# A two-block vision tower on one core: bias and class token added by VectorE, first layer norm on ScalarE, second router woven between halves of the output projection

## The chip, the cores and the metric

One core of a Trainium2 chip runs the whole network in one launch. The time is device microseconds, the median over runs of the kernel. A run of the profiler gives the span (first to last instruction) and one row for every instruction. Engines: PE is TensorE, PEld its weight loads, DVE VectorE, ACT ScalarE, POOL GpSimd, SP the queue that issues most DMAs.

## The reference

Input: 32 images of 3x64x64. All arithmetic is float32.

```
h = patches(x) @ W.T + b                     # 16 patches of 768 values per image, D = 128
h = concat(cls_tok, h)                       # 17 tokens per image, 544 tokens
h = h + retention(layernorm(h))              # 8 heads of 16, decay mask, group norm, SiLU gate, w2
h = h + moe0(layernorm(h))                   # 2 shared + 8 routed experts (top 2), hidden 512, GELU
h = h + attention(layernorm(h))              # 8 heads of 64, head-mixing th1 before and th2 after softmax, w_out
x = layernorm(h)
p, i = top_k(softmax(x @ Wg), 2)             # 32 experts, capacity 43 per expert
h = h + sum over the two: p * (relu(x @ W1[i] + b1[i]) @ W2[i] + b2[i])
```

Layer norm is (h - mean) / sqrt(var + 1e-5), with no scale of its own.

## The kernel before

The 544 tokens lie in five groups of 119 rows (the last has 68), seven images to a group; `rows(g)` and `cols(g)` give a group's rows and columns. Each engine has one instruction list written by hand in `build`, and semaphores (`wait_ge`, `then_inc`) order the lists among each other. An engine works strictly in the order of its list, so a wait holds up all that stands behind it.

**Front.** SP loads `patch_w`, the six chunks of `patchesT`, `ident`, `w_proj` and further constants. POOL clears tiles and issues five small loads (L516 to L520), then computes the five values `ln_rstd = (var + eps)^-0.5` (`rstd(0)`, L525), and only then issues `before`, `ones`, `room_base` and clears `probs` (L560). PE multiplies six chunks by `patch_w` for every group (L1361 to L1370); a seventh matmul of two rows (`embed_ind`, `embed_rows`) adds the bias or the class token and signals `embed_done`. DVE copies the sum to `h` (`embedded`, L885), and `layernorm(0, ...)` (L869) runs the statistics, the aggregate, the variance and the normalised `xn` (L866), piece by piece over the groups. PE turns `xn` (`turn_tokens(0)`, L1340, with two fillers behind each but the last), ACT copies it to `xT` (`turn_out(0)`, L613), and PE multiplies `xT` by `w_score` (L1385). Before that ACT waits for `w_proj`, writes `w_neg` (L616) and the two halves of `w_score` (L618, L619). A filler is a bf16 matmul of 512 columns whose result is not used.

**Second attention.** PE makes keys per head (`keys`), the scores (`dots(b)`, four batches of eight images; banks of `DOTS_BANK`) and the weighted tokens (`held(b)`, into banks 4 to 7). `folded(half)` makes the combined value and output weights, which ACT copies to `w_f` (`folded_out`). DVE does the softmax: `shifted(b)`, then, after ACT's exponents, `softmaxed(b)`. ACT copies the weighted tiles to `heldT` (`held_to`, two per batch). `project(g)` (L1676) sums eight heads for group g and signals `proj1_done`.

**Third norm and second router, group by group.** DVE adds the projection to h (`attended`), takes statistics, and `normalised3(g)` writes `xm`; its reciprocal root comes from POOL (`rstd(3)`) for groups 0 and 1 and from ACT (`deviation3`) and a DVE reciprocal for the others. PE turns `xm` (`router_turn`), ACT copies (`router_out`), PE makes the logits (`router_logits`), DVE picks and marks the top two (`pick2`, `mark2`), PE ranks the slots (`slot_ranks`), DVE writes `slot` (`place2`), POOL scatters two rows per token to DRAM (`scatter2`, L587). PE's order in it (L1743 to L1776):

```
held(0); wait wf_out 2; held(1); project(0); held(2); project(1); held(3); router_turn(0); fill(1, 3)
router_logits(0); project(2); slot_ranks(0); router_turn(1); fill(1, 3); router_logits(1); project(3); ...
```

**Second experts.** After `fill(FILLS, 6)` PE takes 16 pairs of experts: turns a loaded tile (`pair_turned`, L1788; the tiles are loaded in three pieces after the last scatter, `PIECES`), up, ReLU on ACT (L824), down; DVE adds the bias (L1301), and POOL scatters each pair's rows (`spread_rows2`, L595). The rows come back and are added to h.

Of the kernel before, what the change touches and what calls it, by code (L numbers as in the profile page):

```python
# [11 lines left out]
ALU = mybir.AluOpType  # L12
# [37 lines left out]
DOTS_BANK = (0, 1, 4, 5)  # L50
# [12 lines left out]
FILLS = 32  # L63
# [15 lines left out]
def build(nc, dram, out):  # L79
    with ExitStack() as ctx:  # L80
# [6 lines left out]
        def sem(name):  # L87
            return ctx.enter_context(nc.semaphore(name))
# [90 lines left out]
        with ExitStack() as retention:  # L179
            patchesT = sb_in(retention, "patchesT", [128, KC, T])  # L180
            patch_w = sb_in(retention, "patch_w", [128, KC, D])
            w_proj = sb_in(retention, "w_proj", [128, 4, 128])
            w_neg = sb_in(retention, "w_neg", [128, 128])
            w_score = sb_in(retention, "w_score", [128, 2, 128])
            w_vg = sb_in(retention, "w_vg", [128, 3 * D])
            w_ret_out = sb_in(retention, "w_ret_out", [128, D])
            gn_scale = sb_in(retention, "gn_scale", [GT, D])
            gn_bias = sb_in(retention, "gn_bias", [GT, D])
            decay = sb_in(retention, "decay", [GT, 4, 2, GT])
            kT = sb_in(retention, "kT", [128, 2, T])  # L190
# [16 lines left out]
            embed_ind = sb_in(retention, "embed_ind", [2, GT])  # L207
            embed_rows = sb_in(retention, "embed_rows", [2, D])
# [11 lines left out]
        with ExitStack() as attention1:  # L220
# [10 lines left out]
        small = ["patch_w", "embed_ind", "embed_rows", "ident", "w_proj", "w_vg", "w_ret_out",  # L231
# [6 lines left out]
                    ("embed_rows", "embed_ind"), ("gn_scale", "gn_bias"))  # L238
# [16 lines left out]
        rstd_ready = sem("rstd_ready")  # L255
        stats_ready = sem("stats_ready")
# [239 lines left out]
        def _(pool):  # L496
# [20 lines left out]
            load("embed_ind", embed_ind[:], dram["embed_ind"])  # L517
# [10 lines left out]
            pool.wait_ge(zeroed, 1)  # L528
            rstd(0)
# [78 lines left out]
        def _(act):  # L608
# [5 lines left out]

            here(act, "w_proj")
# [171 lines left out]
            for grp in range(2, GRPS):  # L787
                held_to(grp)
# [18 lines left out]
            second_copy(2, 3)  # L807
            deviation3(4)
            router_out(3)
# [31 lines left out]
        def _(dve):  # L841
# [21 lines left out]
            def normalise(nth, g):  # L863
                width = D if nth == 0 else D - 1
                dve.wait_ge(rstd_ready, max(nth - 1, 0) * G + g + 1)
# [3 lines left out]
            def layernorm(nth, join):  # L869

                for t in range(G + 4):
                    if t < G:
                        join(t).then_inc(h_joined, 1)
                    for late, piece in ((1, stats), (2, aggregate), (3, variance), (4, normalise)):
                        if 0 <= t - late < G:
                            piece(nth, t - late)
# [6 lines left out]
            def embedded(g):  # L883
                dve.wait_ge(embed_done, g + 1)
                return nc.vector.tensor_copy(h[0:rows(g), g, :], ps[0:rows(g), g, 0:D])  # L885

            layernorm(0, embedded)


# [296 lines left out]
            def normalised3(g):  # L1186

                n = rows(g)
                if g < BY_POW:
                    dve.wait_ge(rstd_ready, 2 * G + g + 1)  # L1190
# [43 lines left out]
            variance(3, 0)  # L1234
            attended(1)
            normalised3(0)
# [9 lines left out]
            mark2(1)  # L1246
            attended(3)
            normalised3(2)
            aggregate(3, 3)
            place2(1)  # L1250
            pick2(2)
            mark2(2)
            attended(4)
            normalised3(3)
            aggregate(3, 4)
            place2(2)
# [71 lines left out]
        def _(pe):  # L1328
# [32 lines left out]
            for c in range(KC - 1):  # L1361
# [3 lines left out]
            here(pe, "embed_ind", "embed_rows")  # L1365
            pe.wait_ge(patches_loaded[KC - 1], 16)
            for g in range(G):
                n = rows(g)
                mm(ps[0:n, g, 0:D], patchesT[:, KC - 1, cols(g)], patch_w[:, KC - 1, :], False, False)
                mm(ps[0:n, g, 0:D], embed_ind[:, 0:n], embed_rows[:], False, True).then_inc(embed_done, 1)  # L1370
# [305 lines left out]
            def project(g):  # L1676
                n = rows(g)
                pe.wait_ge(held_out, -(-IMGS * (g + 1) // PER) if g < LAST else GRPS)
                if g >= 1:
                    pe.wait_ge(h_joined, 3 * G + g)  # L1680
                for hh in range(H):
                    last = mm(ps[0:n, OUT_BANK, 0:D], heldT[:, hh, cols(g)], w_f[:, hh, :], hh == 0, hh == H - 1)
                last.then_inc(proj1_done, 1)
# [79 lines left out]
            fill(1, 3)  # L1763
            router_logits(2)
            project(4)
            slot_ranks(2)
            router_turn(3)
            fill(1, 3)
# [50 lines left out]
def lay_out(i):  # L1819
# [9 lines left out]
    a["embed_rows"] = np.stack([i["L0_tok_b"], i["cls_tok"].reshape(D)])  # L1829
    is_cls = (np.arange(GT) % S == 0)  # L1830
    a["embed_ind"] = np.stack([~is_cls, is_cls]).astype(f)
# [83 lines left out]
```

## Time and profile before

| | us |
|---|---|
| median of 3 runs (lowest, highest) | 214.84 (214.46, 215.52) |
| the profiled execution's own time | 214.55 |
| its span | 212.3 |
| PE, DVE, ACT, POOL busy | 177.5, 101.7, 73.1, 79.6 |
| mean granted TensorE clock, share of 2.4 GHz | 0.903 |

What follows is worked out on the time axis of the span. The profiled execution ran 2.25 us longer than its span and 0.29 us less than the median. PE is busy for 84% of the span, but busy time is an average over stages: the rows at the end of this part show at which places another engine or a transfer ended a wait.

### The profile page before, as it was taken

The numbers are of one execution on the slowest core, as the hardware profiler recorded it, in microseconds if no ns is written. First come the engines' busy times: TensorE is split into PE (matmuls) and PEld (weight loads), VectorE is DVE, ScalarE is ACT, GpSimd is POOL, SyncE is SP. The second block draws the span as 40 slices with busy tenths as digits, with TensorE's granted clock in tenths as the row PEclk, the third lists the DMA queues.
The fourth block names the chain that finished last, engine by engine and source line by source line (L and its number), as shares of the span: only waits on it lengthen the run. The fifth ranks groups of instructions, "written<-read, shape, count | busy, mean of one in ns | idle before, by whom it ended". The sixth has DMA issues, their size and how long they took to land.

```text
span 212.3 us, 3836 instructions
## 1 busy us (share of the span) xinstructions
PE 177.5 (84%) x1347; PEld 133.5 (63%) x1351; DVE 101.7 (48%) x373; ACT 73.1 (34%) x219; POOL 79.6 (37%) x104
## 2 busy tenths in 40 slices
PE   6995799998899699999999889959687968986700
PEld 2972555876777499999869476438574435754400
DVE  0048366978546116884214726636356622332204
ACT  2002151654335355566710275165313102332200
POOL 8009123500677016887510400001155801655710
PEclk9999589998558999999999999999999995898755
DMA  6949989990021319992131159980001145111132
GB/s 192 293 157 356 329 282 320 347 394 18 25 51 33 87 34 256 297 376 100 37 100 33 35 146 364 411 176 14 3 24 36 46 94 66 43 32 32 46 106 73
DMA packets 18956, 31.12 MB, mean 147 GB/s; under 512 B 4838, under 2 KB 12517, under 8 KB 18554
## 3 DMA queue, kind: packets, MB, share of 16 engines
q1 hardware_dynamic: 15552, 27.15, 40.2%
q0 software_dynamic: 2784, 3.31, 6.0%
q10 hardware_dynamic: 602, 0.42, 0.7%
q8 instruction: 11, 0.18, 0.4%
q14 instruction: 7, 0.06, 0.1%
HBM read 23.52 MB, written 7.40 MB: 146 GB/s over the span
## 4 chain that ended last, share of the span: by engine, by line
PE 53%; POOL 12%; issue 12%; DMA 9%; DVE 7%; ACT 3%; another core or an unknown queue 1%; SPq 1%; ACTq 0%; POOLq 0%; DVEq 0%
PE ps L1330 50%; POOL rooms L587 5%; POOL rooms L549 4%; DMA xb<-rooms 3%; POOL o_rows L595 2%; DVE xn L866 2%; POOL ln_rstd L525 2%; DMA patchesT<-in_patchesT 2%; DMA rooms<-xm,slot 1%; DMA rooms<-xm,room 1%; DMA o_tok<-o_rows 1%; PE ps L1788 1%; DMA o_rows<-o_sb,result_row 1%; ACT hid L824 1%
## 5 line engine op out<-in xcount | busy, mean ns | idle before, releaser
L556 POOL DMA_INDIRECT o_rows<-o_sb,result_row x16 | 21.0, 1312 | 17.9 <-DVE o_sb L1073 14.9
L525 POOL TENSOR_TENSOR ln_rstd<-ln_var,minus_half 119x1 f32<-119x1 f32 x12 | 6.8, 571 | 48.5 <-DVE ln_var L860 48.2
L728 ACT ACTIVATE hid_b<-ps,w_ring 128x128 f32<-128x128 f32 x64 | 18.3, 369 | 14.9 <-PE ps L1330 14.1
L595 POOL DMA_INDIRECT o_rows<-o_sb,result_row x16 | 15.1, 944 | 18.0 <-DVE o_sb L1301 13.8
L549 POOL DMA_INDIRECT rooms<-xm,room x10 | 11.4, 1145 | 15.7 <-issue 15.7
L1330 PE MATMUL ps<-w_ring,hid_b 128*128 128x128 f32 x128 | 17.0, 276 | 0.3 <-ACT hid_b L728 0.3
L1330 PE MATMUL ps<-xbT,w_ring 128*128 128x128 f32 x128 | 16.9, 275 | 0.0
L824 ACT ACTIVATE hid<-ps,moe_b 128x64 f32<-128x64 f32 x32 | 8.3, 311 | 24.2 <-PE ps L1330 19.8
L1330 PEld LDWEIGHTS ps<-w_ring,hid_b 128*128 128x128 f32 x128 | 15.6, 192 | 0.5 <-ACT hid_b L728 0.5
L1330 PEld LDWEIGHTS ps<-xbT,w_ring 128*128 128x128 f32 x128 | 15.6, 192 | 0.0
L1330 PE MATMUL ps<-filler 128*128 128x512 bf16 x51 | 14.2, 409 | 1.6 <-DVE filler L878 1.5
L587 POOL DMA_INDIRECT rooms<-xm,slot x10 | 11.0, 1097 | 9.5 <-DVE slot L1222 7.4
L1330 PE MATMUL ps<-x2T,m 128*128 128x128 f32 x64 | 13.0, 338 | 1.7 <-DVE x2T L1296 1.0
L1330 PEld LDWEIGHTS ps<-x2T,m 128*128 128x128 f32 x64 | 11.5, 251 | 2.8 <-DVE x2T L1296 1.6
L905 DVE TENSOR_TENSOR sd<-ps,decay 119x476 f32<-119x476 f32 (+1 forms) x20 | 10.8, 603 | 3.4 <-PE ps L1330 3.2
L1301 DVE TENSOR_TENSOR o_sb<-ps,moe_b 128x128 f32<-128x128 f32 x16 | 4.6, 290 | 15.2 <-PE ps L1330 12.2
L1073 DVE TENSOR_TENSOR o_sb<-ps,b_all 128x128 f32<-128x128 f32 x16 | 4.7, 292 | 15.0 <-PE ps L1330 12.3
L1330 PE MATMUL ps<-xT,w_s 128*128 128x272 f32 x32 | 10.9, 503 | 0.0
L613 ACT COPY xT<-ps 128x119 f32<-128x119 f32 (+1 forms) x15 | 3.6, 252 | 20.9 <-PE ps L1340 14.5
L1330 PE MATMUL ps<-w_f,heldT 128*119 128x128 f32 (+1 forms) x80 | 9.9, 277 | 0.0
L1330 PEld LDWEIGHTS ps<-filler 128*128 128x128 bf16 x55 | 5.8, 112 | 6.1 <-DVE filler L878 1.5
L1330 PE MATMUL ps<-patch_w,patchesT 128*119 128x128 f32 (+1 forms) x60 | 9.1, 311 | 0.5 <-DMA patchesT<-in_patchesT 0.5
(209 smaller groups left out, 361.2 us busy)
## 6 DMA issues: line engine op xcount, KB each, us to landing
w_ring<-in_w_routed SPq DMA_DIRECT2D x16, 514.0 KB, 6.3
m<-in_m SPq DMA_DIRECT2D x2, 2048.0 KB, 12.8
rooms<-zeros SPq DMA_DIRECT2D x8, 330.0 KB, 5.6
patchesT<-in_patchesT SPq DMA_DIRECT2D x6, 272.0 KB, 4.8
xb<-rooms SPq DMA_DIRECT2D x16, 66.0 KB
w_s<-in_w_s SPq DMA_DIRECT2D x2, 512.0 KB, 6.1
moe_b<-in_moe_b SPq DMA_DIRECT2D x2, 512.0 KB, 16.8
rooms<-zeros SPq DMA_DIRECT2D x1, 792.0 KB, 6.8
```

The source lines that it names most:

```text
L525: nc.gpsimd.tensor_tensor(ln_rstd[:, g:g + 1], ln_var[:, g:g + 1], minus_half[:], ALU.pow).then_inc(rstd_ready, 1)
L549: nc.gpsimd.indirect_dma_start(rooms[:], bass.IndirectOffsetOnAxis(ap=room[0:n, g, k:k + 1], axis=0), xm[0:n, g, k, :], None).then_inc(sca ...
L556: nc.gpsimd.indirect_dma_start(o_rows[:], bass.IndirectOffsetOnAxis(ap=result_row[:, b:b + 1], axis=0), o_sb[:, b, :], None).then_inc(o_sc ...
L587: nc.gpsimd.indirect_dma_start(rooms2[:], bass.IndirectOffsetOnAxis(ap=slot[0:n, g, k:k + 1], axis=0), xm[0:n, g, k, :], None).then_inc(sc ...
L595: nc.gpsimd.indirect_dma_start(o_rows[:], bass.IndirectOffsetOnAxis(ap=result_row2[0:past_, j:j + 1], axis=0), o2_sb[0:past_, j, :], None) ...
L728: nc.scalar.activation(hid_b[:, b % RING, c, :], ps[:, b % 2, c * BS:(c + 1) * BS], ACT.Gelu, bias=w_ring[:, b % WRING, FF + c:FF + c + 1] ...
L824: nc.scalar.activation(hid2[:, e, :], ps[:, 2 + j % 2, at:at + ROOM], ACT.Relu, bias=moe_b1[:, e:e + 1]).then_inc(hid2_ready, 1)
L866: nc.vector.tensor_scalar(xn[:, g, 0:width], h[:, g, 0:width], mv[:, g, 0:1], ln_rstd[:, g:g + 1], ALU.subtract, ALU.mult).then_inc(xn_rea ...
L905: nc.vector.tensor_tensor(sd[0:n, g % 2, r, :, :, 0:n], src, decay[0:n, r, :, 0:n].unsqueeze(2).to_broadcast([n, 2, 2, n]), ALU.mult).then ...
L1073: nc.vector.tensor_tensor(o_sb[:, b, :], ps[:, 4 + b % 2, 0:D], bias, ALU.add).then_inc(block_out, 1)
L1301: nc.vector.tensor_tensor(o2_sb[:, j, :], ps[:, 4 + j % 2, 0:D], moe_b2[:, j, :], ALU.add).then_inc(o2_ready, 1)
L1330: return nc.tensor.matmul(out_, lhsT, rhs, start=first, stop=last)
```

## The change

1. Front: the bias and the class token become a full tile `embed_rows` of 119 x 128 that DVE adds while it reads the sum; the two-row matmuls are gone, and the last two chunks alternate by group. The norm's root, its normalised tile and the order of ACT's list are new: ACT takes the root of the variance (`deviation0`), DVE the reciprocal and `shift0 = -mean * rstd`, ACT writes `xn = rstd * h + shift0` (`normalised0`). ACT's copies of `w_score` stand behind the fourth turned group. POOL no longer computes `rstd(0)`, so its later loads and its clear of `probs` follow at once.
2. Second attention: `held(0)` is taken before `dots(2)`, `held(1)` right after `folded(1)`; the scores of batches 2 and 3 use banks 0 and 1 again.
3. Router: each projection from group 2 on is cut into two halves of four heads, and the router's steps stand between the halves; the single fillers there are gone. DVE normalises a group before it waits for the next projection, and ACT's list follows.
4. `FILLS` goes from 32 to 40.

```diff
-DOTS_BANK = (0, 1, 4, 5)
+DOTS_BANK = (0, 1, 0, 1)
-FILLS = 32
+FILLS = 40
@@ POOL
-            load("embed_ind", embed_ind[:], dram["embed_ind"])
-            pool.wait_ge(zeroed, 1)
-            rstd(0)
@@ ACT
+            def deviation0(g):
+                act.wait_ge(aggr_ready, g + 1)
+                nc.scalar.activation(ln_std[:, g:g + 1], mv[:, g, 1:2], ACT.Sqrt, bias=eps_col[:, 0:1]).then_inc(std0_ready, 1)
+            def normalised0(g):
+                act.wait_ge(shift0_ready, g + 1)
+                nc.scalar.activation(xn[:, g, :], h[:, g, :], ACT.Identity, bias=shift0[:, g:g + 1],
+                                     scale=ln_rstd[:, g:g + 1]).then_inc(xn_ready, 1)
+            act.wait_ge(zeroed, 1)
+            nc.scalar.activation(warm[:], eps_col[0:1, 0:1], ACT.Sqrt)
             here(act, "w_proj")
             nc.scalar.mul(w_neg[:], w_proj[:, 3, :], -1.0).then_inc(proj_negated, 1)
-            act.wait_ge(score_done, 2)
-            nc.scalar.copy(w_score[:, 0, :], ps[:, 7, 0:128]).then_inc(score_out, 1)
-            nc.scalar.mul(w_score[:, 1, :], ps[:, 7, 128:256], -1.0).then_inc(score_out, 1)
-            turn_out(0)
+            deviation0(0); deviation0(1); normalised0(0)
+            deviation0(2); normalised0(1); turn_out(0, (0,))
+            deviation0(3); normalised0(2); turn_out(0, (1,))
+            deviation0(4); normalised0(3); turn_out(0, (2,))
+            normalised0(4); turn_out(0, (3,)); score_weights_out(); turn_out(0, (4,))
...
-            for grp in range(2, GRPS):
+            for grp in range(2, 6):
                 held_to(grp)
             router_out(0)
-            deviation3(2)
+            held_to(6)
+            held_to(7)
             second_copy(0, 3)
             router_out(1)
+            deviation3(2)
             second_copy(1, 3)
+            router_out(2)
             deviation3(3)
-            router_out(2)
...
@@ DVE
-            layernorm(0, embedded)
+            def embedded(g):
+                dve.wait_ge(embed_done, g + 1)
+                nc.vector.tensor_tensor(h[0:rows(g), g, :], ps[0:rows(g), g, 0:D], embed_rows[0:rows(g), :],
+                                        ALU.add).then_inc(h_joined, 1)
+            def root_inverse0(g):
+                dve.wait_ge(std0_ready, g + 1)
+                nc.vector.reciprocal(ln_rstd[:, g:g + 1], ln_std[:, g:g + 1]).then_inc(var_ready, 1)
+            def shift(g):
+                dve.wait_ge(var_ready, g + 1)
+                nc.vector.tensor_scalar(shift0[:, g:g + 1], mv[:, g, 0:1], ln_rstd[:, g:g + 1], -1.0,
+                                        ALU.mult, ALU.mult).then_inc(shift0_ready, 1)
+            here(dve, "embed_rows")
+            for t in range(G + 1):
+                if t < G: embedded(t)
+                if t >= 1: root_inverse0(t - 1)
+                if t < G: stats(0, t)
+                if t >= 1: shift(t - 1)
+                if t < G: aggregate(0, t)
...
             variance(3, 0)
+            normalised3(0)
             attended(1)
-            normalised3(0)
             aggregate(3, 1)
             variance(3, 1)
             pick2(0)
             mark2(0)
+            normalised3(1)
+            place2(0)
             attended(2)
-            normalised3(1)
             aggregate(3, 2)
-            place2(0)
...
@@ PE
-            for c in range(KC - 1):
+            for c in range(KC - 2):
...
+            pe.wait_ge(patches_loaded[KC - 2], 16)
+            embed(KC - 2, 0)
+            embed(KC - 2, 1)
             pe.wait_ge(patches_loaded[KC - 1], 16)
             for g in range(G):
-                mm(ps[0:n, g, 0:D], patchesT[:, KC - 1, cols(g)], patch_w[:, KC - 1, :], False, False)
-                mm(ps[0:n, g, 0:D], embed_ind[:, 0:n], embed_rows[:], False, True).then_inc(embed_done, 1)
+                if g >= 2:
+                    embed(KC - 2, g)
+                embed(KC - 1, g).then_inc(embed_done, 1)
...
+            pe.wait_ge(xq_loaded, 16 * PER)
+            held(0)
+            pe.wait_ge(dots_read, 2)
             dots(2)
             dots(3)
             folded(1)
-            pe.wait_ge(xq_loaded, 16 * PER)
+            held(1)
+            pe.wait_ge(wf_out, 2)
             pe.wait_ge(dots_read, BATCHES)
-            held(0)
-            pe.wait_ge(wf_out, 2)
-            held(1)
-            project(0)
+            project(0, every)
             held(2)
-            project(1)
+            project(1, every)
+            router_turn(0)
             held(3)
-            router_turn(0)
-            fill(1, 3)
             router_logits(0)
-            project(2)
+            project(2, early)
             slot_ranks(0)
             router_turn(1)
-            fill(1, 3)
+            project(2, late)
             router_logits(1)
-            project(3)
+            project(3, early)
...
```

`early` is heads 0 to 3 and `late` heads 4 to 7; `project` waits for its inputs ahead of its first half and signals `proj1_done` behind its last.

## Rows read from the trace of the kernel before

**Rows 1.** Chain of waits, whole span: start us, length us, what.

```profile
18.64 3.44 DVE xn L866
185.30 2.21 another core or an unknown queue
```

**Rows 2.** Timeline, 4 to 28.5: start us, us, engine, line, operation, tiles, [idle before <-releaser].

```profile
11.83 0.47 PE L1330 MATMUL ps<-embed_rows,embed_ind 2*119 2x128 f32 x2
...
12.78 0.31 ACT L616 ACTIVATE w_neg<-w_proj 128x128 f32<-128x128 f32 x1 [10.76 <-DMA w_proj<-in_w_proj]
...
18.56 0.58 POOL L498 DMA_DIRECT2D before<-in_before  x1
...
20.16 1.82 POOL L560 MEMSET probs<- 128x2048 f32 x1
...
22.81 4.00 PE L1330 MATMUL ps<-xT,w_score 128*128 128x272 f32 x8 [0.30 <-ACT xT L613]
...
27.98 0.87 PE L1330 MATMUL ps<-qT,kT 32*119 32x238 f32 x10
```

**Rows 3.** Timeline, 143 to 178: the third norm's pieces.

```profile
152.17 0.29 DVE L852 BATCH_NORM_STATS2 bn<-h 119x6 f32<-119x128 f32 x1
...
152.63 0.17 DVE L856 BATCH_NORM_AGGREGATE mv<-bn 119x2 f32<-119x6 f32 x1
...
152.83 0.29 ACT L793 ACTIVATE ln_std<-mv,eps_col 119x1 f32<-119x1 f32 x1 [3.41 <-DVE mv L856]
...
156.31 0.15 DVE L1193 RECIPROCAL ln_rstd<-ln_std 119x1 f32<-119x1 f32 x1
```

**Rows 4.** Busy time by stretch: A:B length, PE PEld DVE ACT POOL busy, PEclk, DMA share, GB/s.

```profile
21.00:22.00 1.00, 0.00 (x0) 0.00 (x0) 1.00 (x1) 0.00 (x0) 0.99 (x1) 0.53 1.11 283
...
140.00:142.00 2.00, 0.00 (x0) 0.00 (x0) 0.69 (x2) 2.00 (x5) 0.00 (x0) 1.00 0.94 197
...
155.78:159.78 4.00, 3.19 (x26) 2.52 (x26) 2.10 (x12) 0.74 (x3) 2.14 (x3) 1.00 0.12 29
...
174.00:175.00 1.00, 0.72 (x4) 0.49 (x4) 0.54 (x3) 0.00 (x0) 0.00 (x0) 0.83 1.12 256
```

**Rows 5.** Timeline, 118 to 148: keys, folded weights, scores, first projection.

```profile
120.07 0.62 ACT L736 ACTIVATE m_x<-ps 128x512 f32<-128x512 f32 x1
...
120.98 3.90 PE L1330 MATMUL ps<-xT,m_x 128*128 128x272 f32 x16 [0.44 <-ACT xT L613]
...
130.70 3.60 PE L1330 MATMUL ps<-out_mixed,w_t 128*128 128x512 f32 x8
...
134.23 1.15 PE L1330 MATMUL ps<-keysT,xT 128*32 128x136 f32 x32
...
142.03 1.28 ACT L786 ACT_TABLE_LOAD   x1
...
142.74 2.01 PE L1330 MATMUL ps<-w_f,heldT 128*119 128x128 f32 x16
```

**Rows 6.** Timeline, 143 to 178: slots of groups 0 and 2, last scatter.

```profile
152.94 0.22 DVE L1222 TENSOR_REDUCE slot<-place_of 119x2 uint32<-119x64 f32 x1
...
161.06 0.22 DVE L1222 TENSOR_REDUCE slot<-place_of 119x2 uint32<-119x64 f32 x1
...
168.56 1.11 POOL L587 DMA_INDIRECT rooms<-xm,slot  x1 [0.31 <-issue]
```

**Rows 7.** Timeline, 143 to 198: fillers, first pairs, POOL's scatters of them.

```profile
165.25 7.07 PE L1330 MATMUL ps<-filler 128*128 128x512 bf16 x31
...
173.81 0.44 PE L1788 MATMUL ps<-ident,xb 128*128 128x128 f32 x2 [1.50 <-DMA xb<-rooms]
...
176.41 0.47 PE L1788 MATMUL ps<-ident,xb 128*128 128x128 f32 x1 [0.77 <-DMA xb<-rooms]
...
178.99 0.95 POOL L595 DMA_INDIRECT o_rows<-o_sb,result_row  x1 [9.32 <-DVE o_sb L1301]
...
185.00 0.94 POOL L595 DMA_INDIRECT o_rows<-o_sb,result_row  x1 [0.30 <-issue]
```

More of the change, by code:

```diff
@@ L228, in build @@
         o2_sb = sb("o2_sb", [128, PAIRS, D])
-        small = ["patch_w", "embed_ind", "embed_rows", "ident", "w_proj", "w_vg", "w_ret_out",
+        small = ["patch_w", "embed_rows", "ident", "w_proj", "w_vg", "w_ret_out",
                  "gn_scale", "gn_bias", "parity", "decay", "centre_w", "gate_w", "gate_b", "iota", "b1_cols", "b2_all", "sb2_all", "route_c", "room_base", "pair_ids", "spare_row",
@@ L237, in build @@
                     ("before", "ones", "room_base"),
-                    ("embed_rows", "embed_ind"), ("gn_scale", "gn_bias"))
+                    ("gn_scale", "gn_bias"))
         loaded, landed = {}, {}
@@ L864, in normalise @@
                 width = D if nth == 0 else D - 1
-                dve.wait_ge(rstd_ready, max(nth - 1, 0) * G + g + 1)
+                dve.wait_ge(rstd_ready, (nth - 2) * G + g + 1)
                 nc.vector.tensor_scalar(xn[:, g, 0:width], h[:, g, 0:width], mv[:, g, 0:1], ln_rstd[:, g:g + 1],
                                         ALU.subtract, ALU.mult).then_inc(xn_ready, 1)
[L869 to L876, printed above, removed]
             nc.vector.memset(filler[:], 1.0).then_inc(filler_ready, 1)
@@ L884, in embedded @@
                 dve.wait_ge(embed_done, g + 1)
-                return nc.vector.tensor_copy(h[0:rows(g), g, :], ps[0:rows(g), g, 0:D])
-            layernorm(0, embedded)
+                nc.vector.tensor_tensor(h[0:rows(g), g, :], ps[0:rows(g), g, 0:D], embed_rows[0:rows(g), :],
[9 more added lines that the diff above has]
+            for t in range(G + 1):
+                if t < G:
+                    embedded(t)
+                if t >= 1:
+                    root_inverse0(t - 1)
+                if t < G:
+                    stats(0, t)
+                if t >= 1:
+                    shift(t - 1)
+                if t < G:
+                    aggregate(0, t)
             here(dve, "decay", "parity")
@@ L1364, in _, with embed @@
                     mm(ps[0:rows(g), g, 0:D], patchesT[:, c, cols(g)], patch_w[:, c, :], c == 0, False)
[L1365 removed]
+            def embed(c, g):
+                return mm(ps[0:rows(g), g, 0:D], patchesT[:, c, cols(g)], patch_w[:, c, :], False, c == KC - 1)
+            pe.wait_ge(patches_loaded[KC - 2], 16)
+            embed(KC - 2, 0)
+            embed(KC - 2, 1)
             pe.wait_ge(patches_loaded[KC - 1], 16)
             for g in range(G):
[L1368 to L1370 removed]
+                if g >= 2:
+                    embed(KC - 2, g)
+                embed(KC - 1, g).then_inc(embed_done, 1)
             here(pe, "w_proj")
@@ L1674, in held, with project @@
                 last.then_inc(held_done, 1)
-            def project(g):
+            def project(g, heads_of):
                 n = rows(g)
[L1678 to L1681, printed above, removed]
+                if heads_of[0] == 0:
+                    pe.wait_ge(held_out, -(-IMGS * (g + 1) // PER) if g < LAST else GRPS)
+                    if g >= 1:
+                        pe.wait_ge(h_joined, 3 * G + g)
+                for hh in heads_of:
                     last = mm(ps[0:n, OUT_BANK, 0:D], heldT[:, hh, cols(g)], w_f[:, hh, :], hh == 0, hh == H - 1)
-                last.then_inc(proj1_done, 1)
+                if heads_of[-1] == H - 1:
+                    last.then_inc(proj1_done, 1)
             def router_turn(g):
@@ L1742, in _ @@
             folded(1)
-            pe.wait_ge(xq_loaded, 16 * PER)
+            held(1)
+            pe.wait_ge(wf_out, 2)
             pe.wait_ge(dots_read, BATCHES)
-            held(0)
-            pe.wait_ge(wf_out, 2)
-            held(1)
-            project(0)
+            early, late, every = range(0, H // 2), range(H // 2, H), range(H)
+            project(0, every)
             held(2)
-            project(1)
+            project(1, every)
+            router_turn(0)
             held(3)
-            router_turn(0)
-            fill(1, 3)
             router_logits(0)
-            project(2)
+            project(2, early)
             slot_ranks(0)
             router_turn(1)
-            fill(1, 3)
+            project(2, late)
             router_logits(1)
-            project(3)
+            project(3, early)
             slot_ranks(1)
             router_turn(2)
-            fill(1, 3)
+            project(3, late)
             router_logits(2)
-            project(4)
+            project(4, early)
             slot_ranks(2)
             router_turn(3)
-            fill(1, 3)
+            project(4, late)
             router_logits(3)
@@ L1828, in lay_out @@
     a["patch_w"] = i["L0_tok_W"].T.reshape(KC, 128, D).transpose(1, 0, 2)
-    a["embed_rows"] = np.stack([i["L0_tok_b"], i["cls_tok"].reshape(D)])
     is_cls = (np.arange(GT) % S == 0)
-    a["embed_ind"] = np.stack([~is_cls, is_cls]).astype(f)
+    a["embed_rows"] = np.where(is_cls[:, None], i["cls_tok"].reshape(1, D), i["L0_tok_b"][None]).astype(f)
     a["ident"] = np.eye(128, dtype=f)
```

38 lines of the change are left out of this document (30 added, 8 removed).

## The prediction

> **What bounds the kernel now.** I read the chain of waits first, then the timeline of the three stages that the change touches, then the clock by stretch. No one engine bounds the kernel; each stage has its own last wait.
>
> In the front the chain hangs on one DVE instruction: the last normalise starts at 18.64 and takes 3.44 us [rows 1], where a statistics pass over the same 128 columns takes 0.29 [rows 3]. The timeline shows why: POOL issues three loads from 18.56 on and then clears `probs` until 21.98, and DVE ends right behind that, at 22.08 [rows 1, 2]. PE stands idle, its granted clock falls to 1.2 GHz (0.53 in 21 to 22) [rows 4], and the first eight passes on `xT` take 4.00 us from 22.81 on [rows 2]. The same form at 2.4 GHz takes 3.90 us for sixteen [rows 5].
>
> In the attention PE waits from 139.7 to 142.06 for ACT's copy of `w_f` (PE busy 0.00 in 140 to 142) [rows 4], and the first projection starts at 142.74 [rows 5]. Then a group costs 4.06 us: slots of groups 0 and 2 start at 152.94 and 161.06, two groups apart [rows 6]. A 2.0 us projection stands whole between two serial steps of the router. The last scatter ends at 169.67 [rows 6]. The first pairs' tiles land 4.14 us later, at 173.81 [rows 7], after 1.5 us of idle PE behind the fillers; the clock is falling by then (0.83 in 174 to 175) [rows 4], so the first pairs run at 1.2 GHz.
>
> **Front.** The two-row matmuls go (one per group, 0.4 us each) [rows 2]. PE would be through with the embedding near 12.6, three single matmuls after the first of them at 11.83; but that is not what ends the stage, since ACT begins with the wait for `w_proj`, which it got at 12.78 [rows 2]. `embed_rows` grows from 1.0 to 59.5 KB and POOL's later loads (55 KB) come early, all ahead of that transfer: at the 283 GB/s of [rows 4] 0.4 us. `w_neg` then starts at 13.18, and the first root about 0.15 us behind it, at 13.33, ending at 13.62.
>
> From there each group costs one loop through two engines, since DVE waits for the root of a group before it takes the statistics of the next: reciprocal 0.15 (the next instruction starts as it ends), statistics 0.29 and a hop of 0.03, aggregate 0.17 and 0.03, root 0.29 and 0.03 [rows 3]: 0.99. Four loops end the fifth root at 17.6. Its tail: reciprocal and shift 0.18 each, normalise on ACT, PE's turn 0.30 to 0.38, ACT's copy 0.22, four hops of 0.03. The trace has no ACT instruction with both a scale and a bias per row; its nearest are `w_neg` at 0.31 (same 128 columns) [rows 2] and `m_x` at 0.62 (512) [rows 5]. I take 0.37, near the first. Tail 1.4: PE starts on `xT` at 19.0, 3.8 us before 22.81.
>
> The Trainium skill ("ScalarE: Activation LUTs", Rules for kernel authors) would leave adds and multiplies on VectorE, and (What ACT_TABLE_LOAD costs) adds about 93 ns for each per-row operand. By that the normalise is an estimated 0.48 us and the front gains 3.7. I keep 3.8: only the last group's normalise lies on the path.
>
> POOL's three loads (1.6 us) and its clear of `probs` (1.82) [rows 2] now follow `gn_bias`, which is issued by 5, and end near 8.7, before DVE's first norm instruction, so nothing is left for the 3.44 us to wait on. The table for roots is loaded at the start, in cover of the patches. What is late next is DVE's first decay, whose ten small constants are issued by 13.2; by 22 I count on them.
>
> PE no longer stands idle for 2.9 us: turns and fillers fill 0.6 to 0.7 of each loop. If its clock stays at 2.4 GHz, the eight passes take 1.95 instead of 4.00: 2.0 more. Bounds of the front: 1.4 (loops of 1.6 us) to 6.8 (loops of 0.8).
>
> **Attention.** `folded(0)` ends at 134.2 as now. Then `held(0)` 0.75, two scores 1.15 and `folded(1)` 3.45, 0.2 of gaps: PE ends at 139.7 [rows 5]. DVE's scores of batches 2 and 3 come 0.75 later than now, but ACT's exponents no longer stand behind `held_to(0)` at 139.75, so the softmax ends at 141.3 instead of 145.02. ACT copies `w_f` by 140.3, and `project(0)` starts at 140.4, 2.3 us earlier. Behind that copy ACT loads a table (1.28) [rows 5] and copies two weighted tiles (1.12), until 143.0: `held(2)` waits for them, 0.7 us of idle PE, which is the wait that takes the old one's place. `project(1)` ends at 145.7, `router_turn(0)` follows (its tile is ready at 144.6, as it is normalised before the wait for the next projection), and slot 0 is written at 149.0, not 153.16.
>
> **Router.** In one loop of before (155.78 to 159.78) PE is busy 3.19 and DVE 2.10 [rows 4]. The filler of about 0.4 goes, so PE's own 2.8 is the floor of the new loop. What stands above it is the path through DVE, in the new order: from the end of a projection add, statistics and aggregate 0.8 (the add like the statistics) [rows 3], pick and mark 0.75 and normalise 0.6, which is the rest of DVE's 2.10. So the turn starts 2.15 us after a projection ended, and turn (0.3) and second half (1.0) end 1.3 later: 3.45 a group, against 4.06. Slots at 149.0, 152.3, 155.7, and, as no projection is left, 159.2 and 161.4. POOL needs 1.42 per scatter, two a group [rows 6]: from 156.0 on it is never idle for more than 0.7 and ends at 164.8, 4.9 us before 169.67. I take 4.7 for hops that I don't see. Bounds: 2.3 (only the first projection is earlier) and 5.6 (POOL alone from slot 0 on would end at 163.5, less what the landing adds).
>
> **Fillers and pairs.** 31 fillers took 7.07 us, 0.22 each [rows 7]; eight more are 1.8 us. Ranks of group 4 end at 160.9, forty fillers at 169.7; the tiles land at 169.0. The 0.7 us of overrun costs nothing: PE has about 1.3 us of work before the second piece, 2.6 us behind the first [rows 7]. Without idle time ahead, the first pairs run at 2.4 GHz. POOL's first scatter then comes about 0.9 earlier from the landing, and the next four can be 1.24 apart (0.94 and a gap of 0.30 at 185.00) [rows 7] where now the first and the fifth, at 178.99 and 185.00, are 6.01 apart: 0.9 + 1.0, of which I take 1.7. Bounds: -0.8 (the overrun unhidden, no gain of clock) to 2.7. The stall of 2.21 us at 185.30 [rows 1], which no unit of this core released, I leave where it is.
>
> **Sum.** 3.8 + 2.0 + 4.7 + 1.7 = 12.2. From the profiled execution, 214.55, that is 202.35; it lay 0.29 under the median of the runs, so I predict 202.6. What the stages in between do shifts as a whole: they wait for engines, and their transfers (weights, cleared rooms) were issued long before.
>
> **Rivals.**
> 1. *The clock falls all the same.* In 21 to 22 it fell 2.3 us into an idle stretch; in 140 to 142 it stayed at 1.00 through 2.3 us [rows 4]. So short gaps can go either way, and the front's turns leave a third of PE's time open. Without the 2.0: 204.6. Without the pairs' 1.7 too: 206.3.
> 2. *The front's loop through ACT and DVE is the new bound.* Each instruction waits for the other engine; with hops of 0.15 instead of 0.03, or `w_proj` late, a loop is 1.6 us, the front gains 1.4, PE is half idle and its clock falls: 207.0. For it: five engine changes a group where there was one. Against: [rows 3] show hops of 0.03.
> 3. *Root and identity evict each other's table.* The front alternates them, seven switches at 1.28 [rows 5]: 9.0 us into the front, its clock gain gone: 202.6 + 9.0 + 2.0 = 213.6. Against: `m_x`, a multiply on ACT, ran between two exponent stages with no load beside it [rows 5]. The Trainium skill ("ScalarE: Activation LUTs", Table sets: the hidden batching unit) says that identity is in every set, which would make this rival nothing.
> 4. *Slower: the router's stage at 1.2 GHz.* Its four single fillers are gone and every step waits on DVE or ACT. Five projections of 2.0 us would take 4.1 each, by the ratio of 4.00 to 1.95: +10.5, front +2.0, pairs' +1.7: 216.8. It decides from the point where the clock is down for most of 140 to 161. Against: the clock held at 1.00 in 140 to 142 and in 155.78 to 159.78 [rows 4], with more idle time than will be left.
>
> **Chances.** Forecast 0.58 (its own range 200.0 to 204.0), rival 1 0.20, rival 2 0.12, rival 3 0.03, rival 4 0.05, and 0.02 that gains and losses cancel. Range 199.8 to 207.5: the low end has the front at its best loops and the pairs at 2.7, the high end holds rivals 1 and 2. A measurement here tells about 0.5% from no change: faster 0.93, same 0.02, slower 0.05.
>
> **What would show it.** Front: no normalise above 0.6 us; first pass on `xT` near 19.0; clock 1.00 from 15 to 28. Attention: `project(0)` 9.7 us after `folded(0)` starts (before: 12.0). Router: slots 3.4 apart, POOL's scatters nearly without gaps after the third group. End: no idle PE between the last filler and the first turned pair, pairs at 2.4 GHz. Wrong would be: a root that starts well after its aggregate, a table load between roots, `held(2)` waiting more than 1 us, or fillers that end over 1.3 us after the tiles have landed.

## The result and the profile after

The kernel after takes 201.48 us (median of 10 runs, 200.44 to 204.73), the kernel before 214.92 (10 runs, 211.52 to 217.76) on the same chip: ratio 0.946, 95% interval 0.939 to 0.954. The forecast was 202.6. The profiled execution of after took 201.21 us, its span 198.9, its mean granted clock 0.933. Below, a ratio compares a run with runs of the kernel before on its own chip and leaves out executions over 1.5% above the fastest of the same kernel, which leaves two of before beside `x_pool`, `y_pool_late`, `y_front_old` and `y_front_pool`, while the medians hold all. Executions of one kernel lie 4 to 6 us apart here, so I read the parts of a microsecond from distances within a stage. In the fences, rows between the ones shown are left out.

The front, in the timeline of after:

```profile
11.28 2.01 PE L1375 MATMUL ps<-patch_w,patchesT 128*119 128x128 f32 x16 [0.43 <-DMA patchesT<-in_patchesT]
13.11 0.31 ACT L634 ACTIVATE w_neg<-w_proj 128x128 f32<-128x128 f32 x1 [10.65 <-DMA w_proj<-in_w_proj]
13.33 0.28 ACT L617 ACTIVATE ln_std<-mv,eps_col 119x1 f32<-119x1 f32 x1
14.24 0.29 ACT L617 ACTIVATE ln_std<-mv,eps_col 119x1 f32<-119x1 f32 x1 [0.64 <-DVE mv L888]
14.44 0.48 ACT L622 ACTIVATE xn<-h,shift,ln_rstd 119x128 f32<-119x128 f32 x1
...
18.96 2.10 PE L1375 MATMUL ps<-xT,w_score 128*128 128x272 f32 x8 [0.32 <-ACT xT L612]
...
21.97 1.10 PE L1375 MATMUL ps<-qT,kT 32*119 32x238 f32 x16 [0.26 <-DVE qT L940]
```

The 3.44 us normalise of [rows 1] is gone. The roots come 0.93 apart, PE starts on `xT` at 18.96 (22.81 in [rows 2]), and its eight passes take 2.10, not 4.00; the scores (`qT,kT`) start at 21.97, not 27.98. The stretches show PE busy for over 70% of each and the clock at 1.00 throughout; the last two belong to the fillers and the landing of the pairs' tiles (columns as in [rows 4]):

```profile
13.00:16.00 3.00, 2.17 (x14) 1.44 (x14) 1.99 (x15) 2.00 (x7) 0.00 (x0) 1.00 0.67 148
16.00:19.00 3.00, 2.33 (x11) 0.86 (x11) 1.20 (x8) 2.69 (x11) 0.11 (x1) 1.00 0.92 317
19.00:22.00 3.00, 2.74 (x12) 1.82 (x13) 1.64 (x3) 0.81 (x2) 0.00 (x0) 1.00 1.04 403
...
158.00:162.00 4.00, 3.95 (x20) 1.78 (x19) 0.25 (x1) 0.00 (x0) 0.00 (x0) 1.00 0.19 39
162.00:166.00 4.00, 3.10 (x23) 2.19 (x21) 1.51 (x7) 1.04 (x4) 0.00 (x0) 1.00 0.96 173
```

The attention and the router, in the timeline:

```profile
124.77 3.60 PE L1375 MATMUL ps<-out_mixed,w_t 128*128 128x512 f32 x8
...
134.40 1.28 ACT L816 ACT_TABLE_LOAD   x1
134.43 2.01 PE L1375 MATMUL ps<-w_f,heldT 128*119 128x128 f32 x16
137.06 0.75 PE L1375 MATMUL ps<-probsT,xq 32*128 32x136 f32 x16 [0.62 <-ACT heldT L791]
142.45 0.22 DVE L1267 TENSOR_REDUCE slot<-place_of 119x2 uint32<-119x64 f32 x1
145.53 0.22 DVE L1267 TENSOR_REDUCE slot<-place_of 119x2 uint32<-119x64 f32 x1
149.13 0.22 DVE L1267 TENSOR_REDUCE slot<-place_of 119x2 uint32<-119x64 f32 x1
152.17 0.22 DVE L1267 TENSOR_REDUCE slot<-place_of 119x2 uint32<-119x64 f32 x1
154.28 0.22 DVE L1267 TENSOR_REDUCE slot<-place_of 68x2 uint32<-68x64 f32 x1
156.88 1.11 POOL L586 DMA_INDIRECT rooms<-xm,slot  x1 [0.30 <-issue]
```

From the start of `folded(0)` to the first projection it is 9.66 us (12.04 in [rows 5]), to the start of the last scatter 32.11 (37.86 by [rows 5, 6]). The fillers, the landing and the first scatters of results:

```profile
153.78 8.79 PE L1375 MATMUL ps<-filler 128*128 128x512 bf16 x39
162.19 0.16 DVE L1337 TENSOR_TENSOR result_row<-xb,spare_row 128x2 uint32<-128x2 uint32 x1 [3.94 <-DMA xb<-rooms]
162.41 0.38 PE L1842 MATMUL ps<-ident,xb 128*128 128x128 f32 x2
164.41 0.33 PE L1842 MATMUL ps<-ident,xb 128*128 128x128 f32 x1 [0.63 <-DMA xb<-rooms]
166.17 0.95 POOL L594 DMA_INDIRECT o_rows<-o_sb,result_row  x1 [8.18 <-DVE o_sb L1346]
169.93 0.94 POOL L594 DMA_INDIRECT o_rows<-o_sb,result_row  x1 [0.30 <-issue]
```

No idle PE lies ahead of the first pair. POOL's first scatter of results comes 9.29 after the last one of tokens started (10.43 by [rows 6, 7]), its fourth 13.05 (15.19 in before, where it starts at 183.75).

Sum by the two profiles: front and its clock 5.93 (`folded(0)` starts at 124.77; 130.70 in [rows 5]), attention and router 5.75. The spans differ by 13.4 (212.3 to 198.9), which leaves 1.7 for the end; the executions' own times differ by 13.34 (214.55 to 201.21). The forecast had 12.2.

### The profile page after: what moved, and what is told of

Its sections match the earlier page's. It is cut to its first block, busy times and chain, and to the rows that moved or that the text cites. A ratio compares the mean times of both kernels' runs of the same rounds, so it can differ in the third digit from the quotient of the medians.

```text
span 198.9 us, 3829 instructions
## 1 busy us (share of the span) xinstructions
PE 169.0 (85%) x1342; PEld 128.0 (64%) x1345; DVE 98.8 (50%) x373; ACT 76.4 (38%) x230; POOL 76.2 (38%) x98
## 4 chain that ended last, share of the span: by engine, by line
PE 54%; DMA 12%; POOL 12%; issue 10%; DVE 5%; ACT 4%; SPq 3%; ACTq 0%; POOLq 0%; DVEq 0%
PE ps L1375 50%; POOL rooms L586 5%; POOL rooms L548 4%; DMA w_proj<-in_w_proj 4%; DMA xb<-rooms 3%; POOL o_rows L594 2%; PE ps L1842 2%; DMA rooms<-xm,slot 1%; DMA rooms<-xm,room 1%; DMA o_tok<-o_rows 1%; SPq L413 1%; DMA o_rows<-o_sb,result_row 1%; PE ps L1626 1%; SPq L409 1%; ACT ln_std L617 1%
## 5 line engine op out<-in xcount | busy, mean ns | idle before, releaser
L526 POOL TENSOR_TENSOR ln_rstd<-ln_var,minus_half 119x1 f32<-119x1 f32 x7 | 4.0, 570 | 35.9 <-DVE ln_var L892 35.9
L1375 PE MATMUL ps<-filler 128*128 128x512 bf16 x56 | 15.0, 406 | 1.6 <-DVE filler L901 1.5
L1375 PE MATMUL ps<-x2T,m 128*128 128x128 f32 x64 | 11.0, 299 | 0.3 <-DVE x2T L1341 0.3
L1375 PE MATMUL ps<-w_f,heldT 128*119 128x128 f32 (+1 forms) x80 | 10.4, 277 | 0.7 <-DVE h L1227 0.7
L1375 PEld LDWEIGHTS ps<-x2T,m 128*128 128x128 f32 x64 | 10.0, 219 | 1.1 <-issue 0.6
L1375 PE MATMUL ps<-m,hid 128*64 128x128 f32 x64 | 7.5, 315 | 3.5 <-ACT hid L856 3.3
L1375 PEld LDWEIGHTS ps<-w_f,heldT 128*119 128x119 f32 (+1 forms) x80 | 9.3, 176 | 1.2 <-issue 0.8
```

The lines of the kernel that those rows point to most:

```text
L526: nc.gpsimd.tensor_tensor(ln_rstd[:, g:g + 1], ln_var[:, g:g + 1], minus_half[:], ALU.pow).then_inc(rstd_ready, 1)
L1375: return nc.tensor.matmul(out_, lhsT, rhs, start=first, stop=last)
```

## Experiments

### POOL's order in the front

Five kernels ask what ended the front's stall: POOL's work moved, or the norm moved to ACT.

In the kernel before (`x_pool`; `x_memset` moves the clear alone):

```diff
-            pool.wait_ge(zeroed, 1)
-            rstd(0)
             load("before", ...); load("ones", ...); load("room_base", ...)
...
             nc.gpsimd.memset(probs[:], 0.0).then_inc(probs_zero, 1)
+            pool.wait_ge(zeroed, 1)
+            rstd(0)
```

> The kernel before, with one edit: POOL's three loads (before, ones, room_base) and its clear of probs stand ahead of its powers for the first norm. Theory (the last normalise of 3.44 us on DVE was held up by POOL's loads and clear beside it): that normalise takes about 0.35 us, PE starts on xT near 19.7 instead of 22.81 (3.1 earlier), its clock stays at 2.4 GHz and the eight w_score passes take about 2.0 instead of 4.0. In all about 5 us less than before: 209.8. Rival 1 (the clock falls all the same): 3.1 less, 211.8. Rival 2 (the long normalise is not POOL's doing): no change, 214.9, and the normalise stays above 3 us.

> The kernel before with POOL's clear of probs alone moved ahead of its powers; its three loads stay behind them. It tells which of the two held up DVE's last normalise. Theory (both did: DVE waits until POOL is through with what it runs then): the normalise takes 1.6, the time of the three loads, PE starts on xT at about 21. Rival (only the clear, which writes on-chip memory, held it up): normalise 0.35, PE starts near 19.4, as with both moved. Other rival (the issue of the loads alone): still above 3.

In the timeline of `x_pool`, the last normalise and the first passes, and then the first projection:

```profile
18.33 0.35 DVE L866 TENSOR_SCALAR xn<-h,mv,ln_rstd 119x128 f32<-119x128 f32 x1 [0.21 <-POOL ln_rstd L525]
19.32 2.10 PE L1330 MATMUL ps<-xT,w_score 128*128 128x272 f32 x8 [0.31 <-ACT xT L613]
...
22.33 1.10 PE L1330 MATMUL ps<-qT,kT 32*119 32x238 f32 x16 [0.26 <-DVE qT L895]
...
136.76 1.29 PE L1330 MATMUL ps<-probsT,xq 32*128 32x136 f32 x16 [2.38 <-ACT w_f L742]
137.98 3.01 PE L1330 MATMUL ps<-w_f,heldT 128*119 128x128 f32 x16
```

The normalise is short, PE starts 3.49 earlier and the scores 5.65 earlier (22.33): all but 0.36 of what the new front gives, though 0.31 of it is only DVE's first copy, which came earlier in this execution (12.10; 12.41 in before). The time is 211.39 (ratio 0.989, 0.975 to 1.002; the profiled one 210.32), and this interval includes no change, so the gain is shown by the rows of the front and not by the time. The rows show where 1.5 us of it went back: at the end of the old attention's wait for `w_f` the clock fell this time (0.50 from 137 to 140), so the projection behind it started 0.5 later against `folded(0)` than in before and took 3.01, not 2.01.

In the timeline of `x_memset` (212.35; ratio 0.988, 0.982 to 0.995) the normalise runs beside POOL's loads:

```profile
20.07 0.59 POOL L498 DMA_DIRECT2D before<-in_before  x1
20.15 0.35 DVE L866 TENSOR_SCALAR xn<-h,mv,ln_rstd 119x128 f32<-119x128 f32 x1 [0.21 <-POOL ln_rstd L525]
```

So the loads alone did not hold it; the first rival stands for the normalise. PE's start at 22.23 can't be set against the others: the patches came late here, and the clock was 0.50 from 18 to 20.

The kernel after with the two orders of its own front:

```diff
 # y_pool_late, on POOL of the kernel after
+            pool.wait_ge(aggr_ready, 1)
             load("before", before[:], dram["before"])
 # y_front_old: the kernel after with all of the front's edits undone
 # y_front_pool: y_front_old with POOL's order of x_pool
```

> The kernel after with POOL's three loads and its clear of probs held back until the first aggregate of the first norm is there (about 12.8), so that they run beside the new norm's loop. Theory (POOL's work held up a DVE instruction that writes and reads on-chip memory only; of the new loop ACT does the normalise and is not held up, but DVE's statistics and small instructions stand in the loop): one DVE instruction of the loop is held up for about 3 us, PE starts on xT near 22, with the clock fall 201.5 + 3 to 5 = 204.5 to 206.5. Rival (only DVE's two-operand normalise is held up by POOL, statistics and reciprocals are not; moving it to ACT is then what makes the front proof against POOL): at most 0.3 us, 201.5 to 201.8.

> The kernel after with the whole front as before (two-row matmuls, POOL's powers, DVE's normalise, ACT's old list); attention, router and fillers as after. Theory (the parts add up): the front's 3.8 and its clock's 2.0 to 2.2 are lost, 201.5 + 6.0 = 207.5. Rival (part of the front's gain is given back later, for instance because later weights or cleared rooms land at a time of their own): less than 5 us lost, below 206.5, with a stage behind the front that starts earlier against the front's end than in the kernel after.

> The kernel after with the front as before, but with POOL's three loads and its clear of probs ahead of POOL's powers. Theory (most of the front's gain is that POOL does nothing else beside DVE's last normalise; ACT's norm itself is worth little): PE starts on xT near 19.7 where the kernel after has 18.96, clock at 2.4 GHz: 201.5 + 0.8 = 202.3. Rival 1 (ACT's norm carries the gain): above 205. Rival 2 (the clock needs the filled loops of the new front): start near 19.7 but passes of 4 us, 204.4.

In the timeline of `y_pool_late` POOL's clear runs amid the new loop:

```profile
17.65 1.83 POOL L560 MEMSET probs<- 128x2048 f32 x1
17.93 0.48 ACT L623 ACTIVATE xn<-h,shift,ln_rstd 119x128 f32<-119x128 f32 x1
18.06 0.16 DVE L915 RECIPROCAL ln_rstd<-ln_std 119x1 f32<-119x1 f32 x1 [0.19 <-ACT ln_std L618]
18.14 0.28 DVE L885 BATCH_NORM_STATS2 bn<-h 119x6 f32<-119x128 f32 x1
18.33 0.20 DVE L920 TENSOR_SCALAR shift<-mv,ln_rstd 119x1 f32<-119x1 f32 x1
```

None is longer than in after. The theory fell and the rival holds (202.27; ratio 0.945, 0.936 to 0.955): neither ACT's normalise nor DVE's small instructions wait for the clear. So there are two cures, either enough: take POOL's clear away from DVE's normalise, or the normalise away from DVE.

`y_front_old` took 206.15 (0.960, 0.946 to 0.973); its scores start at 26.22, 4.25 later than in after. Here the clock fell only at 23, so the passes took 2.80 and part of the price was spared: from the first pass to the scores it is 4.02, against 5.17 in before and 3.01 in after. The front's clock term depends on the execution, here 1.0 and in before 2.2. `y_front_pool` took 203.80 (0.952, 0.939 to 0.965), between the theory and rival 2; rival 1 fell. Its passes start at 20.50, with the last normalise at 18.40: the clock was 0.50 from 16 to 19, which slowed turns and fillers. Rival 2 is half right: the clock did fall, but in the loop, not in the passes.

### The attention's order

```diff
 # y_held_old (and DOTS_BANK as before)
-            held(0); wait dots_read 2; dots(2); dots(3); folded(1); held(1); wait wf_out 2
+            dots(2); dots(3); folded(1); wait dots_read BATCHES; held(0); wait wf_out 2; held(1)
             project(0, every)
```

> The kernel after with the attention's order as before (scores of batches 2 and 3 and folded(1) ahead of held(0), the wait for w_f ahead of held(1), banks 0, 1, 4, 5); front, halves and fillers as after. Theory (the order gives the 2.3 that the forecast took for it): the first projection starts about 12.0 after folded(0) instead of 9.66, PE has an idle stretch of about 2.3 ahead of it, the loop behind it is as in the kernel after (slots 3.1, 3.6, 3.0, 2.1 apart): 201.5 + 2.3 = 203.8. If the clock falls in that idle stretch, as it did in the run with POOL's loads moved in the kernel before (first projection 3.01 instead of 2.01), 1.0 to 1.5 more: 205.0. Rival (the first slot waits for something else, the softmax of the last batches or the table load, so that most of the 2.3 isn't on the path): slot 0 less than 1 us later against folded(0), 202.2.

In its timeline:

```profile
135.80 0.77 PE L1375 MATMUL ps<-probsT,xq 32*128 32x136 f32 x16 [2.38 <-ACT w_f L772]
136.49 3.61 PE L1375 MATMUL ps<-w_f,heldT 128*119 128x128 f32 x16
145.43 0.22 DVE L1267 TENSOR_REDUCE slot<-place_of 119x2 uint32<-119x64 f32 x1
```

The first projection starts 12.05 after `folded(0)` (124.44), 2.39 later than in after, and slot 0 comes 3.31 later: the other 0.9 is the clock, which fell to 0.50 just behind the wait (1.00 until 136, 0.70 from 136 to 137, 0.50 from 137 on). Slots are 3.08, 3.58, 3.06 and 2.09 apart, as in after. 205.77 (0.968, 0.959 to 0.977): the theory with its clock clause, which said 205.0.

### Halves and fillers

```diff
 # y_whole
-            router_logits(g); project(g + 2, early); slot_ranks(g); router_turn(g + 1); project(g + 2, late)
+            router_logits(g); project(g + 2, every); slot_ranks(g); router_turn(g + 1)
 # y_fill_back, behind the turns of groups 1 to 3
             router_turn(g)
+            fill(1, 3)
             project(g + 1, late)
```

> The kernel after with projections of groups 2 to 4 whole again on PE (DVE's and ACT's new orders, the attention's order and the missing single fillers stay): router_logits(g), project(g+2), slot_ranks(g), router_turn(g+1), router_logits(g+1). Theory (the halves themselves carry the gain: PE stands idle for 0.5 to 0.6 between each turn and its logits, which a half projection covers): slots about 3.9 apart instead of 3.1 to 3.6, the last scatter 1.5 to 2 us later: 201.5 + 1.7 = 203.2. Rival (DVE's order, which normalises a group before it waits for the next projection, and the missing fillers carry it; the path through DVE sets the loop): slots as in the kernel after within 0.2, 201.5 to 201.8.

> The kernel after with one filler back behind the second, third and fourth router turn, ahead of the late half. Theory (the router's loop runs through PE's late half, so each filler lengthens it by what it takes): 0.2 to 0.4 a loop, slots 3.4, 3.9 and 3.0 apart, last scatter 0.5 to 0.8 later: 202.2. Rival (PE has slack in the loop, 0.3 to 0.7 of idle time, and the missing fillers gave nothing): slots as in the kernel after within 0.1, 201.5.

The first and the last slot in the timeline of `y_whole`:

```profile
143.12 0.22 DVE L1267 TENSOR_REDUCE slot<-place_of 119x2 uint32<-119x64 f32 x1
...
155.18 0.22 DVE L1267 TENSOR_REDUCE slot<-place_of 68x2 uint32<-68x64 f32 x1
```

`folded(0)` starts at 124.56 here, so slot 0 comes 0.88 later than in after (its ranks stand behind a whole projection); then 3.31, 3.60, 2.46 and 2.69 follow, and the last scatter starts 0.85 later. Neither theory nor rival: whole projections don't cost 0.5 a loop, which fits a loop set by DVE's path, but the first ranks pay. The time, 203.58 (0.955, 0.946 to 0.964), is near the theory's 203.2 for another reason in part: in this profile the clock also fell ahead of the fillers (see below).

With the fillers back slots are 3.30, 3.73, 3.40 and 2.09 apart and the last scatter starts 0.69 later: the theory. The time does not show it (201.75; 0.943, 0.938 to 0.949), so 0.7 us at this place is within what executions scatter.

### The number of fillers

```diff
 # y_fills32
-FILLS = 40
+FILLS = 32
 # x_fills40, in the kernel before
-FILLS = 32
+FILLS = 40
```

> The kernel after with 32 fillers ahead of the experts instead of 40. The last filler then ends about 160.7 where the first pair's tiles land at 162.2: PE idle for 1.5 us. Theory (those 1.5 us of idle PE take the clock down for the first pairs, as in the kernel before): first pairs at 1.2 GHz, POOL's first scatter of results 0.9 later from the landing and the next four up to 1.0 further apart: 201.5 + 1.7 = 203.2. Rival (the clock holds through 1.5 us of idle time here, and the pairs were slow before for another reason): granted clock 1.00 behind the landing, 201.3 to 201.6.

> The kernel before with 40 fillers instead of 32. The last filler ends about 174.1, where the tiles land at 173.8. Theory (no idle time, so no fall of the clock at the first pairs): granted clock 1.00 for the first pairs, from landing to POOL's first scatter 4.3 instead of 5.2, the first five scatters about 5.0 apart instead of 6.0: 214.9 - 1.7 = 213.2. Rival (the fall has another cause, as the long run of busy work ahead): clock 0.5 to 0.8 there all the same, 214.9.

Timeline of `y_fills32`, the first two pairs, the fourth, and the first result:

```profile
164.56 0.44 PE L1842 MATMUL ps<-ident,xb 128*128 128x128 f32 x2 [1.28 <-DMA xb<-rooms]
168.83 0.48 PE L1842 MATMUL ps<-ident,xb 128*128 128x128 f32 x1
169.52 0.95 POOL L594 DMA_INDIRECT o_rows<-o_sb,result_row  x1 [9.11 <-DVE o_sb L1346]
```

and of `x_fills40`, the first two pairs, the first result and the fourth:

```profile
172.41 0.38 PE L1788 MATMUL ps<-ident,xb 128*128 128x128 f32 x2
176.26 0.95 POOL L595 DMA_INDIRECT o_rows<-o_sb,result_row  x1 [8.06 <-DVE o_sb L1301]
180.02 0.94 POOL L595 DMA_INDIRECT o_rows<-o_sb,result_row  x1 [0.30 <-issue]
```

Idle PE ahead of the pairs and a fall of the clock go together both ways: 1.28 us of it ahead of the first (and 0.97 ahead of the third), and the granted clock is 0.75 from 166 to 168 and 0.50 from 168 to 170; none ahead of the first, and it stays at 1.00 until 182. From the last scatter of tokens to the first of results it is 10.22 in `y_fills32` (9.29 in after) and 9.17 in `x_fills40` (10.43 in before). `x_fills40` took 212.72 (0.994, 0.989 to 1.000), about 1 us less, against a forecast of 1.7 less. `y_fills32` took 203.30 (0.944, 0.933 to 0.954), no worse than after: in its time the eight fillers can't be seen.

A likely reason is in the profile of a second run of the kernel after, unchanged.

> The kernel after, unchanged, so that the next runs have it on their own chip: 201.5, and the same stages (first pass on xT 5.6 after the first root, slots 3.1, 3.6, 3.0 and 2.1 apart).

`y_after` took 202.93 (0.947, 0.940 to 0.954); its passes start 5.64 behind the first root, its first four slots stand 3.08, 3.54 and 3.10 apart, and the last comes 2.85 behind, not 2.1. Its stretches:

```profile
151.00:152.00 1.00, 0.74 (x10) 0.56 (x10) 0.93 (x4) 0.00 (x0) 0.68 (x1) 1.00 0.18 46
152.00:153.00 1.00, 0.91 (x6) 0.25 (x4) 0.29 (x4) 0.91 (x3) 0.69 (x1) 0.78 0.24 64
153.00:154.00 1.00, 1.00 (x10) 0.56 (x9) 0.41 (x3) 0.78 (x1) 0.69 (x2) 0.50 0.02 4
```

The clock falls in the router's tail, where PE has idle gaps, and the fillers themselves take 9.66 instead of 8.79; the first pair is turned 0.8 after its tiles landed (162.90), and the first result is scattered 10.28 after the last token, no earlier than with 32 fillers (10.22). Of nine profiled kernels with the new router and 40 fillers five did this (fillers 9.5 to 10.5, first result 9.7 to 10.6 behind), four did not (8.8; 9.3 to 9.5).

### A better version

```diff
+            deviation0(0)
             here(act, "w_proj"); w_neg ...
-            deviation0(0)
...
-            nc.scalar.activation(warm[:], eps_col[0:1, 0:1], ACT.Sqrt)
-            for grp in range(2, 6): held_to(grp)
+            held_to(2); held_to(3)
+            nc.scalar.activation(warm[:], eps_col[0:1, 0:1], ACT.Sqrt)
+            held_to(4); held_to(5)
```

> The kernel after with two moves on ACT: the first group's root ahead of the wait for w_proj, and the table load for the roots behind the third and fourth weighted tile instead of ahead of them. Theory (both lie on the path: the first root waited from 12.73 to 13.33 for w_neg, and held(2) waited 0.62 for tiles that stood behind a table load of 1.28): root 0.5 to 0.6 earlier against the first aggregate, held(2) right behind the first projection, slot 0 about 0.6 earlier against folded(0); 1.1 less than after, 200.4. Rival (the next wait takes their place: w_neg is then late for PE, or held(3) waits for its tiles behind the load): at most 0.3 less, 201.2.

In its timeline:

```profile
137.00 2.01 PE L1377 MATMUL ps<-w_f,heldT 128*119 128x128 f32 x16
138.24 1.28 ACT L818 ACT_TABLE_LOAD   x1
138.94 0.75 PE L1377 MATMUL ps<-probsT,xq 32*128 32x136 f32 x16
144.33 0.22 DVE L1269 TENSOR_REDUCE slot<-place_of 119x2 uint32<-119x64 f32 x1
```

`held(2)` no longer waits, and slot 0 comes 16.99 after `folded(0)` (127.34) instead of 17.68: 0.69, as expected. The root's move gave nothing in this execution: from the first aggregate's end to the first pass on `xT` it is 5.69 (13.71 to 19.40), and 5.68 in `y_after` (13.20 to 18.88), where `w_proj` had landed earlier, against 6.23 in after. By these profiles it can pay only where `w_proj` comes last. Time 200.46 (ratio 0.937, 0.931 to 0.942); `y_after` on the same chip has 0.947, and the intervals just overlap. The 0.69 is shown, the rest of the 1% is not.

## Why the prediction was right, and where its steps were not

The profiles show 13.4 for the 12.2 forecast: of the 1.2 between them the router's term makes 1.05, the front 0.13.

**Front: right in size.** 3.85 for 3.8, and 2.1 (5.93 less 3.85) for the clock's 2.0. What the words had wrong in weight: it derives 3.8 from the new loop, but `x_pool` shows that taking POOL's clear off DVE's normalise gives most of it (3.49, or 3.18 without the earlier first copy). Two steps were off and hidden. ACT's normalise took 0.48, not 0.37: the Trainium skill ("ScalarE: Activation LUTs", What ACT_TABLE_LOAD costs) had given an estimated 0.48 with its price per operand, and the trace agrees. And PE's last embedding matmuls waited for patches until 11.28 and ended at 13.29, not 12.6; that cost nothing, as ACT got `w_proj` only at 13.11 (13.18 forecast), after the first aggregate was done (12.73). Loops took 0.93 for 0.99, so the fifth root ended 0.27 early (17.33 for 17.6), and the tail behind it took 1.63 for 1.4: that 19.0 came out at 18.96 is in part two errors that cancel.

**Attention: right.** 9.66 for 9.7; `held(2)` waited 0.62 for the 0.7 forecast; `y_held_old` gives 2.39 for the 2.3.

**Router: mis-sized, the step that failed.** The term of 4.7 measured 5.75, over its own upper bound of 5.6. On the axis of before (5.93 added) slots end at 148.6, 151.7, 155.3, 158.3 and 160.4, against 149.0, 152.3, 155.7, 159.2 and 161.4. Slot 0 was 0.4 early. The next two steps took 6.68 together for the 6.7 forecast, though turn and late half take 1.20 and not 1.3 (the half's first pass starts 0.16 behind the turn's start, 145.24 and 145.40). And I carried the loop's 3.5 on into the step from slot 2 to slot 3, which took 3.04. The 0.2 held back for unseen hops was not needed. Undone one by one, the order of the attention is worth 2.39 to 3.31, the halves 0.85 and the missing fillers 0.69; the rest, some 1.8, I put down to DVE's and ACT's new orders, but no run shows it: with the old order on DVE, PE's late half and DVE's sum would wait for each other, so these orders could not be undone alone.

**Fillers: right in the profiled execution, not in every one.** The 1.7 is there as what the other stages leave of the span. By POOL's fourth result 2.1 were gained (13.05 against 15.19); 0.4 of it is lost behind that, where both executions stall on something no unit of this core released (2.21 at 185.30 [rows 1]; DVE 1.90 up to 171.95 in after). No time shows the fillers' share: `x_fills40` gained about 1 and `y_fills32` lost nothing clear of its scatter. And the step "the 0.7 us of overrun costs nothing" rests on fillers at 2.4 GHz, and in five of nine profiles the clock fell ahead of them. Rival 1, the clock that falls all the same, is then true of this place and costs about 0.8 (the means of the two sets of first results).

**Rivals.** Two and three fell: hops were 0.03, and no table load stands between the roots. The fourth did not happen in after, where the clock stayed at 1.00 from 140 to 150, but the rows I held against it ([rows 4], 1.00 through 2.3 us of idle PE) were luck: of five profiles with that same wait the clock held in two (before, `x_fills40`) and fell at its end or within 0.6 us behind it in three (`x_pool`, `x_memset`, `y_held_old`).

**Range.** Its low end is not the sum named for it: the front at 6.8 and the pairs at 2.7 give 200.6; 199.8 needs the router's 5.6 as well.

## What to carry to other kernels

Look for the one long instruction whose length no size explains, and at what the neighbour engine does then: reordering two groups of lines on POOL moved the scores of the front nearly as far (5.65 us) as the rewritten front did (6.01). A stretch through which the clock held once is no proof that it holds: price an idle stretch both ways. Whether filling the short gaps ahead of the fillers would keep the clock up is not shown; one filler more a loop did not in the one profile of it (`y_fill_back`, fillers 10.45). In a loop through several engines count each step at its own place; the last rounds have fewer steps than the loop.

## What the runs showed of the hardware

DVE's normalise of 119 x 128 from and to on-chip memory took 0.35 beside POOL's loads (`x_memset`) and 3.44 when POOL's clear followed them; its record starts 1.5 us ahead of the clear's and ends 0.1 behind it [rows 1, 2]. Statistics, reciprocals and one-column multiplies of DVE, and ACT's normalise, ran beside the same clear at their usual length (`y_pool_late`). The Trainium skill ("SBUF — State Buffer", SBUF: two separate sides) has DVE and GpSimd share a pair of ports as an exclusive lock, taken by whichever starts first, for DVE instructions in a two-port mode; the trace agrees that one waits for the whole of the other and that only some instructions are held, but by the starts that it shows DVE came first and still waited. Why is open.

In all fourteen profiles the clock also stands at 0.50 for some 13 to 17 us of the first router (from 46 to 59 in after), behind short idle stretches of PE (in after 0.78 up to 42.12 and 0.47 up to 45.98). From 48 on POOL's scatters are the chain there, and what the clock costs was not measured.
